# The place of the rank product on TensorE and of the first pair's normalisation on GpSimd, in an attention and expert-routing kernel

**Profiler page.** One profiled execution on the slowest core, in us unless ns is written; L12 is line 12 of the kernel. 1 busy time (PEld: TensorE's weight loads), 2 busy tenths in 40 slices (PEclk: granted clock), 3 DMA queues, 4 the chain that ended last, 5 costly groups with the idle time before them and its releaser, 6 DMA issues.

```text
span 1000.0 us, 20069 instructions
## 1 busy us (share of the span) xinstructions
PE 938.8 (94%) x7277; PEld 755.5 (76%) x7277; DVE 656.0 (66%) x1775; ACT 733.9 (73%) x1332; POOL 440.2 (44%) x581
## 2 busy tenths in 40 slices
PE   5989999999999999999999999999999997898984
PEld 5867777777777777777787778778777885897874
DVE  3956556665656665577777877777787676666453
ACT  2368788888788887887887778778777875575752
POOL 4533223233223332345544544554454444577763
PEclk7589999999999999999999999999999998999996
DMA  9099999900000000000000000000000000333365
GB/s 270 1 227 162 232 180 29 7 2 1 1 1 1 2 1 7 28 27 12 22 23 18 22 10 19 23 22 23 22 18 9 15 18 17 76 81 94 98 195 162
DMA packets 116799, 54.34 MB, mean 54 GB/s; under 512 B 39882, under 2 KB 112928, under 8 KB 116704
## 3 DMA queue, kind: packets, MB, share of 16 engines
q1 hardware_dynamic: 103280, 39.05, 26.6%
q0 software_dynamic: 4944, 9.79, 3.0%
q10 hardware_dynamic: 8480, 4.23, 1.6%
HBM read 23.19 MB, written 29.85 MB: 53 GB/s over the span
## 4 chain that ended last, share of the span: by engine, by line
PE 61%; DVE 13%; ACT 12%; issue 5%; DMA 2%; POOL 1%; SPq 0%; POOLq 0%; DVEq 0%
PE attn_ops L947 9%; ACT attn_V L688 7%; PE two_banks L906 7%; PE attn_ring L924 5%; PE attn_ring L926 5%; PE attn_ring L925 5%; PE attn_ring L891 4%; PE attn_ring L893 4%; PE attn_ring L892 4%; PE attn_ring L937 3%; PE attn_ring L1626 3%; PE attn_ring L322 3%; DVE z L79 3%; ACT attn_P L680 2%; PE attn_ring L1604 2%
## 5 line engine op out<-in xcount | busy, mean ns | idle before, releaser
L688 ACT COPY attn_V<-attn_ring 64x512 f32<-64x512 f32 x512 | 297.3, 581 | 130.5 <-PE attn_ring L926 123.2
L599 POOL TENSOR_TENSOR attn_P<-attn_P,attn_inv 128x1024 f32<-128x1024 f32 x64 | 121.9, 1905 | 317.1 <-DVE attn_inv L761 317.1
L675 ACT COPY attn_G<-attn_ring 128x512 f32<-128x512 f32 x256 | 141.2, 598 | 15.6 <-PE attn_ring L893 4.8
L891 PE MATMUL attn_ring<-s_hi,A_hi 128*128 128x256 f32 x512 | 147.6, 288 | 3.8 <-ACT attn_V L688 1.7
L893 PE MATMUL attn_ring<-s_hi,A_lo 128*128 128x256 f32 x512 | 143.0, 279 | 0.0
L892 PE MATMUL attn_ring<-s_lo,A_hi 128*128 128x256 f32 x512 | 142.8, 279 | 0.0
L749 DVE TENSOR_REDUCE attn_top<-two_banks 128x16 f32<-128x1024 f32 x64 | 78.1, 1220 | 85.9 <-PE two_banks L906 85.9
L947 PEld LDWEIGHTS attn_ops<-attn_V,attn_PT 128*64 128x64 f32 x2048 | 112.0, 138 | 23.8 <-issue 18.1
L947 PE MATMUL attn_ops<-attn_V,attn_PT 128*64 128x128 f32 x2048 | 127.6, 278 | 0.7 <-ACT attn_PT L675 0.7
L906 PE MATMUL two_banks<-attn_G,hT 128*64 128x512 f32 x512 | 124.0, 605 | 0.7 <-ACT attn_G L675 0.7
L891 PEld LDWEIGHTS attn_ring<-s_hi,A_hi 128*128 128x128 f32 x512 | 97.4, 190 | 8.2 <-issue 5.4
(11 more groups left out here) (187 smaller groups left out, 1987.6 us busy)
## 6 DMA issues: line engine op xcount, KB each, us to landing
moe_rows<-moe_blank SPq DMA_DIRECT2D x1, 17680.0 KB, 97.3
attn_G<-moe_rows SPq DMA_DIRECT2D x78, 65.0 KB, 1.9
attn_P<-moe_back SPq DMA_DIRECT2D x14, 256.0 KB, 3.9
set_x<-in_x ACTq DMA_DIRECT2D x4, 512.0 KB, 16.2
c_in<-in_ctx SPq DMA_DIRECT2D x16, 128.0 KB, 2.4
ff_x<-in_x SPq DMA_DIRECT2D x16, 128.0 KB, 2.1
out<-y ACTq DMA_DIRECT2D x7, 256.0 KB, 3.8
moe_back<-attn_G POOLq DMA_INDIRECT x78, 2.2
```

Source lines behind the costliest of these rows:

```text
L599: nc.gpsimd.tensor_tensor(pr[:], pr[:], inv[p][:].unsqueeze(2).to_broadcast([P, H, S]), ALU.mult).then_inc(s_P, 1)
L675: nc.scalar.copy(out, ring[bank_of[t]][:]).then_inc(s_free, 1)
L688: ins = nc.scalar.copy(V[n % 2][rows, 2 * p + b, QC * c:QC * c + QC, :], ring[bank_of[t]][rows, :])
L891: nc.tensor.matmul(out, A_hi[:, h, :], s_hi_buf[u][:], start=True, stop=False)
```

**Starting point.**

- median of 3 executions: 999.23 us (998.85 to 1000.43)
- profiled execution: 1001.97 us, span 1000.0 us
- TensorE matmuls, busy: 938.8 us (94%)
- VectorE, busy: 656.0 us (66%)
- ScalarE, busy: 733.9 us (73%)
- GpSimd, busy: 440.2 us (44%)
- mean granted TensorE clock: 0.964 of full speed

**Task.**

```python
h1 = adaln(x, t, norm1_w, norm1_b)
x = mha(h1, h1, attn1_wq, attn1_wk, attn1_wv, attn1_wo, attn1_bo) + x
h2 = adaln(x, t, norm2_w, norm2_b)
x = mha(h2, context, attn2_wq, attn2_wk, attn2_wv, attn2_wo, attn2_bo) + x
h3 = adaln(x, t, norm3_w, norm3_b)
x = glu_ff(h3, ff_w1, ff_b1, ff_w2, ff_b2) + x
...
logits = tokens @ router_w.T
topk_vals, topk_idx = jax.lax.top_k(logits, TOP_K)
weights = jax.nn.softmax(topk_vals, axis=-1)
h = jnp.einsum('td,edf->etf', tokens, w1)
h = jax.nn.gelu(h, approximate=False)
out_all = jnp.einsum('etf,efd->etd', h, w2)
...
x = x + _L0_xcond_ref(_layernorm(x, axis=-1), ...)
x = x + _L0_ffn_ref(_layernorm(x, axis=-1), ...)
```

**Modification.** On TensorE the rank product moves from straight behind the first pair's scores to behind the first two of that pair's four value banks. On GpSimd the first pair's probabilities are normalised after the routed rows are filled and sent, and no longer before. Both act in steps that route; in the others the order is what it was. No work is added or taken away.

```diff
--- before.py
+++ after.py
@@ -620,12 +620,12 @@
                     intake_a.add_bias(pool, ka)
                 if r is not None:
                     ff.ratios(pool, r)
-                normalise(n, 0)
                 if r is not None:
                     ff.fill_rows(pool, r)
                     for t in range(2):
                         for c in range(2):
                             ff.send(pool, r, t, c)
+                normalise(n, 0)
                 if 0 <= n - NG < len(ff.stages):
                     ff.split_weights(pool, n - NG)
                 intake_b, kb = intake_of(n + 1)
@@ -981,9 +981,10 @@
                 if third(n) is not None:
                     third_tokens(n)
                 scores(n, 0)
+                values(n, 0, range(0, 2))
                 if r is not None:
                     ff.rank(pe, r)
-                values(n, 0, range(V_JOBS))
+                values(n, 0, range(2, V_JOBS))
                 if finishes(n):
                     weighted_sum(n, 0)
                 if f == 0:
```

**After the run.** Change in run time: -1.5%.

The changed kernel takes 984.42 us (median of four, 983.27 to 985.32), the kernel before 999.60 us in the same comparison: a ratio of 0.985, 95% interval 0.983 to 0.986. The gain is 15.2 us.

What follows compares the result with a forecast made beforehand. TensorE was taken to bound the thirteen routing steps. Gains less the new wait net about 1.1 us a step; eleven steps give about 12 us, so 987.5 us, range 984.5 to 993.5.

Steps and rivals of the forecast that it cites:

- The wait removed: TensorE's rank product, straight after the first scores, would no longer wait for VectorE's one-hot counts: 0.9 us a step.
- The wait before the token transposes: On TensorE, most of the 0.2 us wait there may go, as ScalarE and VectorE follow the earlier value copies.
- a free bank: Value products behind the rank product would find the fourth bank emptied by ScalarE in time: 0.3 us more.
- a new wait at the first hidden product: TensorE, reaching this product about 1.2 us earlier, may wait 0.2 us for VectorE's slot counts: given back.
- Eleven steps, and nothing in the last two: About 1.1 us a step in eleven routing steps; none in the last two, where no such wait shows.
- The GpSimd half costs nothing: On GpSimd, normalisation moves from 624.3 to about 627.4; its reader comes about 12 us later, so nothing is lost.
- The rival: Later 1.9 us GpSimd pass stretches VectorE's second-pair work: 0.3 us net loss in 13 steps, about 1003 us; slower 0.03.

**Why the prediction was right in direction and short in size.**

**The main cause.** TensorE's rank product waited 0.89 us a step for VectorE's one-hot counts, while the four value banks behind it needed nothing from them. Moved behind two of the banks, it waits for nothing. With this move alone the kernel took 984.8 us, as against 1000.6 us before it and 984.4 us with both parts, so TensorE's order is the whole of the gain. That it is mainly the wait is shown by a kernel in which the rank product stayed in its place and only the counts came earlier: 989.1 us, a step of 28.03 us instead of 29.01.

**The wait removed, 0.9 us a step: right.** Early counts alone gave 0.98 us a step.

**The wait before the token transposes, entered at 0.1 us a step: mis-sized.** This is the step that failed. The prediction held that TensorE bounds the step and followed TensorE's own queue: 0.9 us for the rank wait, 0.3 us for a free bank, and less 0.2 us for a new wait at the first hidden product. That is 1.0 us; of the wait before the token transposes, read as 0.2 us at most, 0.1 us was left in the sum of 1.1. The timelines of one step have it otherwise (start, duration, instruction), first before:

```profile
613.77 1.94 PE L906 MATMUL two_banks<-attn_G,hT 128*64 128x512 f32 x8
...
618.05 3.57 ACT L688 COPY attn_V<-attn_ring 64x512 f32<-64x512 f32 x6 [4.10 <-PE attn_ring L926]
...
622.07 0.39 PE L311 MATMUL attn_ring<-s_hi,B_hi 128*128 128x256 f32 x1
...
627.06 0.48 DVE L371 SCALAR_TENSOR_TENSOR ff_hid<-tps,rowsT,ff_gate 128x256 f32<-128x256 f32 x1 [0.85 <-ACT ff_gate L357]
...
627.60 0.44 PE L96 MATMUL tps<-ident,z 128*128 128x128 f32 x2 [0.20 <-DVE ff_hid L371]
```

and after, in a step whose scores (L906) start at 604.58 and whose first value copy starts at 607.46:

```profile
611.98 0.36 PE L311 MATMUL attn_ring<-s_hi,B_hi 128*128 128x256 f32 x1
...
616.47 0.48 DVE L371 SCALAR_TENSOR_TENSOR ff_hid<-tps,rowsT,ff_gate 128x256 f32<-128x256 f32 x1 [0.85 <-ACT ff_gate L357]
...
617.13 0.38 PE L96 MATMUL tps<-ident,z 128*128 128x128 f32 x2
```

Counted from the scores, the first hidden product (L311) moved from 8.30 to 7.40 us, 0.90 us, close to the 1.0 us forecast for TensorE's queue. The token transposes (L96) moved from 13.83 to 12.55 us, 1.28 us, and the step as a whole by 1.35 us. So 0.45 us was gained behind the first hidden product, where the prediction had 0.1 us.

The reason is the path. What the transposes waited for is the feed-forward's second gated block (L371), which VectorE makes out of the PSUM bank that they write next. The way to it runs through ScalarE, which drains the value banks one after the other, then makes the exponential and the gates. Its first value copy began 4.28 us behind the scores before and 2.88 us after, 1.40 us earlier: the wait of 0.89 us and the rank product's own time of 0.47 us, which no longer stand ahead of the first bank, are 1.36 us of it. The gated block came 1.40 us earlier too, at 12.37 instead of 13.77 us, and the transposes then no longer wait; TensorE itself is the limit. The new wait of the first hidden product came about as forecast: it starts at 7.40 us, and at 7.20 us in the kernel that has both early counts and the new order. But it cost the step only 0.08 us (27.66 us against 27.58), as TensorE had some slack up to the transposes.

**Eleven steps, and nothing in the last two: wrong.** The last two routing steps had no rank wait, yet each fell by 0.44 to 0.45 us. There too the rank product's own time stood ahead of the first value bank: the first value copy came 0.44 us earlier, although the first hidden product came only 0.13 to 0.14 us earlier. In the last step, which has no token transposes, the fourth hidden product waited for the same gated block before the change, and after it waits under 0.05 us. Timeline before:

```profile
830.19 0.39 PE L311 MATMUL attn_ring<-s_hi,B_hi 128*128 128x256 f32 x1 [0.34 <-DVE ff_hid L371]
```

The kernel with early counts shows the same amount for the order alone, 0.45 us a step. Eleven steps of 1.35 us and two of 0.45 us give 15.8 us, where the prediction had 12; the measured 984.42 us lies 3.1 us below the 987.5 us forecast and 0.08 us below the lower end of the range.

**The GpSimd half costs nothing: right.** GpSimd's new order alone gave 1000.15 us against 1000.55 us. The rival, that the later pass over the probabilities (L599) would stretch VectorE's work and bring the kernel to 1003 us, did not happen: beside the pass, which now runs from 618.39 to 620.30 us, VectorE's second subtraction took 1.22 us and its copy of the transposed context (L109) 0.41 us, as before. Timeline after the change (start, duration, instruction):

```profile
618.39 1.91 POOL L599 TENSOR_TENSOR attn_P<-attn_P,attn_inv 128x1024 f32<-128x1024 f32 x1
618.39 1.22 DVE L754 TENSOR_TENSOR attn_P<-two_banks,attn_top 128x1024 f32<-128x1024 f32 x1
...
619.52 0.41 DVE L109 CAST s_hi<-tps 128x256 fp32r<-128x256 f32 x1
```

The Trainium skill's page "SBUF — State Buffer", section "Who interferes with whom", says that VectorE contends with GpSimd only in its two-port modes or with two SBUF inputs. The trace agrees as far as it goes: the subtraction and the copy read their large input from PSUM and kept their times. The normalisation that runs from SBUF to SBUF, and which the other GpSimd pass meets just ahead of the routing, takes 2.15 us for two instructions instead of 0.60; in which mode it ran no row shows.

**Two banks.** With only one bank ahead of the rank product the kernel took 985.8 us and the step was 27.80 us instead of 27.66. More than two banks were not tried.

**What to carry to other kernels.**

A product that waits for a small late result belongs behind work that is ready, as long as its own reader has slack; here two banks of 0.7 us covered a wait of 0.9 us. Size such a move at the engine through which the chain of waits leaves: what counts is how much earlier the next engine's queue starts, which includes the moved instruction's own time, and holds also in steps in which it never waited. A new wait counts only as far as it lies on that chain: here one of 0.2 us in its start cost 0.08 us.

**What the runs showed of the hardware.**

One GpSimd pass, over the second pair's probabilities of the group before (L599), made the counts late in the first place. In the kernel before, two of VectorE's normalisations (L79) ran beside it; two of the same shape a little earlier show their time without it (timeline; start, duration, instruction):

```profile
610.32 0.60 DVE L79 TENSOR_SCALAR z<-y,mv,rstd 128x128 f32<-128x128 f32 x2
...
612.25 2.15 DVE L79 TENSOR_SCALAR z<-y,mv,rstd 128x128 f32<-128x128 f32 x2
612.41 1.90 POOL L599 TENSOR_TENSOR attn_P<-attn_P,attn_inv 128x1024 f32<-128x1024 f32 x1 [0.49 <-DVE attn_inv L761]
...
614.96 0.73 POOL L87 TENSOR_TENSOR y<-y,bias 128x256 f32<-128x256 f32 x1
...
615.07 0.63 DVE L416 TENSOR_TENSOR ff_diff<-ff_best 128x2 f32<-128x2 f32 x1
```

With only that pass moved behind the routing ratios (L273) the normalisations and the small difference of two SBUF inputs (L416) were shorter, and the counts were ready 1.59 us behind the scores' start instead of 2.77:

```profile
606.47 0.73 POOL L263 TENSOR_TENSOR ff_x<-ff_x,y 128x256 f32<-128x256 f32 x1
...
606.66 0.89 DVE L79 TENSOR_SCALAR z<-y,mv,rstd 128x128 f32<-128x128 f32 x2
...
608.79 0.14 DVE L416 TENSOR_TENSOR ff_diff<-ff_best 128x2 f32<-128x2 f32 x1
...
609.68 1.91 POOL L599 TENSOR_TENSOR attn_P<-attn_P,attn_inv 128x1024 f32<-128x1024 f32 x1
```

The normalisations took 2.15 us beside the pass, 0.89 us beside GpSimd's shorter addition (L263), and 0.60 us in the first row. The subtraction of two elements a partition took 0.63 against 0.14 us; in the first case it began while GpSimd added a bias (L87).

The setup, which the change does not touch, ran at different granted clocks in the two profiled executions. Busy time of each engine between 40 and 45 us, with the granted clock behind the fifth engine; first before, then after:

```profile
40.00:45.00 5.00, 5.00 (x23) 4.45 (x23) 4.55 (x14) 1.70 (x3) 5.00 (x7) 0.50 0.00 0
```

```profile
40.00:45.00 5.00, 5.00 (x50) 4.71 (x48) 4.90 (x16) 3.29 (x6) 5.00 (x8) 1.00 0.00 0
```

TensorE was busy in all of this stretch in both, at 0.50 (1.2 GHz) in one and 1.00 (2.4 GHz) in the other. In the 5 us ahead of it it had been busy throughout in both as well, at a mean of 0.84 and 0.82. The first keys started at 51.39 and 49.45 us. So of the 18.9 us between the profiled spans 1.9 us come from the setup and 15.8 us from the loop; the timed medians differ by 15.2 us. What set the clock there stays open. In the four profiled executions with the rank product straight behind the scores this stretch ran at 0.50 and the first keys started at 51.4 to 51.7 us; in the four with the rank product behind one or two banks it ran at 1.00 and they started at 49.2 to 49.9 us. No run separates that from chance.
